# Vector products of a recurrent layer with the vector stationary, and part of a decoded weight table moved into the layer that uses it

### What is the reference?

```python
def _L1_ffn_ref(x, ...):                       # per core: x is 256 tokens x 256
    x_norm = layer_norm(x, in_gamma, in_beta)
    thought = x_norm[:, -1, :] @ agg_w + agg_b  # one vector of 256
    for _ in range(4):
        t = layer_norm(thought, pn_gamma, pn_beta)
        t = gelu(t @ d1_w + d1_b)               # d1_w 256 x 1024
        thought = thought + (t @ d2_w + d2_b)   # d2_w 1024 x 256
    broadcast = (thought @ bc_w + bc_b)[:, None, :]
    out = x + sigmoid(x @ gate_w + gate_b) * broadcast
    return layer_norm(out, out_gamma, out_beta)

def _L2_ffn_ref(x, lut, gate_idx, up_idx, down_idx):
    def _ghost_linear(x, idx, lut):
        w = lut[idx]                            # 16 table values
        return jnp.einsum('bsh,oh->bso', x, w)
    h = silu(_ghost_linear(x, gate_idx, lut)) * _ghost_linear(x, up_idx, lut)   # 256 -> 688
    return _ghost_linear(h, down_idx, lut)      # 688 -> 256
```

### What does the change do?

It has two parts. In the thoughts, the vector becomes the stationary operand, repeated over 32 columns, and the weights move, 256 columns at a time, in four column groups of the array, each group summing a quarter of the products into its own 32 partitions of a PSUM bank. The result is a row, so ACT copies the bank to SBUF (`vector_rows`), and one more small product per half (`columns`, with the constants `pick` and `total`) turns it into columns and sums the groups. `SHARES` is dealt out anew: 28 choices and 32 leaves within the thoughts in place of 38 and 44, more of both behind them, and the last 10 choices and 4 leaves in five shares within the table layer, which waits for 42 choices at its start and for all 63 before its first down product. Its gate and up products take turns in three PSUM banks in place of four. ACT's calls of `share` stand ahead of `vector_rows`, and one `meanwhile` per thought stands ahead of `share` in place of behind it.

```diff
@@ -212,9 +212,11 @@
     f1_mean = sb("f1_mean", [P, P])
     th = sb("th", [P, 8, KD])
     thb = sb("thb", [P, KD, P])
-    th_rhs = sb("th_rhs", [P, KD, 2])
+    th_rhs = sb("th_rhs", [P, KD])
+    th_both = sb("th_both", [P, KD, 16, 2])
     hidden = sb("hidden", [P, 6, HC])
     th_mean = sb("th_mean", [P, 4])
+    th_rows = sb("th_rows", [P, D])
 
     a2 = carve("a2", arena_a, {"kbd": (P, 2, BANK), "qT": (P, 2, SEQ), "oT": (P, 2, SEQ)})
     a2w = carve("a2w", arena_a, {"wq": (P, KD, D), "wout": (P, KD, D), "wkv": (DC, 2 * D), "causal": (P, L),
@@ -270,7 +272,9 @@
     units0 = [(t, half) for half in range(HALVES) for t in TILES]
     units = [(t, half) for t in TILES for half in range(HALVES)]
     bank0 = dict(zip(units0, (*ps_s, *ps_out)))
-    table_banks = (ps_x[0], ps_x[1], ps_s[1])
+    def table_bank(i):
+        return ps_x[1] if i < CHUNKS - 2 and i % 2 == 0 else ps_s[1]
+
     score_banks = {1: (ps_s[0], ps_out[0]), 2: (ps_s[0], ps_out[0], ps_out[1]), 3: ps_s}
     up_banks = score_banks[1]
 
@@ -298,10 +303,13 @@
 
     LEAF_AFTER = (-6, -7, -7, -7, -6, -2, -2, 0)
 
-    SHARES = [(0, 5), (2, 2), (3, 3), (3, 4)] + [(3, 4), (2, 4)] + [(3, 3), (1, 1), (4, 4), (2, 3)] * THOUGHTS
-    SHARES[-1] = (0, 3)
-    SHARES += [(0, 0), (3, 2), (4, 4)]
+    SHARES = [(0, 5), (2, 2), (3, 3), (3, 4)] + [(3, 4), (2, 4)] + [(2, 2), (1, 1), (2, 2), (2, 3)] * THOUGHTS
+    SHARES += [(0, 1), (3, 3), (4, 4), (5, 6)]
+    BEHIND = 5
+    SHARES += [(2, 2), (2, 2), (2, 0), (2, 0)]
     SHARES.append(tuple(n - sum(c[k] for c in SHARES) for k, n in enumerate((7 * CHUNKS, 8 * CHUNKS))))
+    FIRST_CHUNKS = -(-GU // BANK)
+    assert sum(c[0] for c in SHARES[:-BEHIND]) >= 7 * FIRST_CHUNKS
     for k in range(len(SHARES)):
         done, made = (sum(c[j] for c in SHARES[:k + 1]) for j in range(2))
         assert not done or made >= 8 * ((done - 1) // 7) + CHOICES[(done - 1) % 7][3], k
@@ -826,6 +834,36 @@
                                         start=k == 0, stop=k == chunks - 1)
                 return ins
 
+            GROUPED, WIDTH = 4, 32
+
+            def up_rows(width):
+                def mm(o):
+                    for k in range(KD):
+                        v = th_rhs[:, k:k + 1].broadcast_to([P, WIDTH])
+                        if width == 2:
+                            v = th_both[:, k].rearrange("p r f -> p (r f)")
+                        for g in range(GROUPED):
+                            ins = pe.matmul(o[g * WIDTH:(g + 1) * WIDTH, 0:D], v, f1["d1"][:, k, g * D:(g + 1) * D],
+                                            start=k == 0, stop=k == KD - 1)
+                    return ins
+                return piece(mm)
+
+            def down_rows():
+                def mm(o):
+                    for i in range(HC // GROUPED):
+                        for g in range(GROUPED):
+                            m = g * (HC // GROUPED) + i
+                            ins = pe.matmul(o[g * WIDTH:(g + 1) * WIDTH, 0:D], hidden[:, 1, m:m + 1].broadcast_to([P, WIDTH]),
+                                            f1["d2"][:, m, :], start=i == 0, stop=i == HC // GROUPED - 1)
+                    return ins
+                return piece(mm)
+
+            def columns(at, rows_of):
+
+                for half in range(KD):
+                    ins = pe.matmul(at(half), th_rows[:, half * P:(half + 1) * P], rows_of, start=True, stop=True)
+                ins.then_inc(th_mm, 1)
+
             def mean(at, src):
                 return products(at, lambda k, m: f1_mean[:, :], range(1), src, KD)
 
@@ -860,12 +898,11 @@
                 width = 2 if n == 0 else 1
                 pe.wait_ge(th_vec, vec.next())
 
-                def up(cols):
-                    return products(16, lambda k, m: f1["d1"][:, k, m * P:(m + 1) * P], cols,
-                                    lambda k: th_rhs[:, k, 0:width], KD, width)
-                up(range(0, HC // 2))
+                up = up_rows(width)
                 spread(th[:, 3, :])
-                up(range(HC // 2, HC)).then_inc(th_mm, 1)
+                moved(up)
+                columns(lambda half: small_at[:, 16:16 + width * HC].rearrange("p (g h f) -> p h g f", h=2, f=width)[:, half],
+                        f1["pick"][:, :, 0:width])
                 if n == 0:
                     output(0, values[1])
                 if n == 1:
@@ -875,8 +912,8 @@
                 if n == 0:
                     pe.wait_ge(d2_centred, 1)
                 pe.wait_ge(th_act, n + 1)
-                products(2, lambda k, m: f1["d2"][:, k, m * P:(m + 1) * P], range(KD), lambda k: hidden[:, 1, k:k + 1], HC)\
-                    .then_inc(th_mm, 1)
+                moved(down_rows())
+                columns(lambda half: small_at[:, 2 + half:3 + half], f1["total"])
                 if n == 0:
                     turned = turn_tokens(0)
                     gate(1)
@@ -970,12 +1007,12 @@
         def ffn_table():
             def gate_up(i):
                 t, n = TILES[i // IC], i % IC
-                if i >= 4:
-                    pe.wait_ge(gu_h, i - 3)
+                if i >= 3:
+                    pe.wait_ge(gu_h, i - 2)
                 r = min(P, INTER - n * P)
                 for j in range(2):
                     for k in range(KD):
-                        ins = pe.matmul(quad[i % 4][0:r, j * P:(j + 1) * P], w_gu[j][:, k, n * P:n * P + r],
+                        ins = pe.matmul(triple[i % 3][0:r, j * P:(j + 1) * P], w_gu[j][:, k, n * P:n * P + r],
                                         xnT[:, k, t * P:(t + 1) * P], start=k == 0, stop=k == KD - 1)
                 ins.then_inc(gu_full, 1)
 
@@ -988,13 +1025,14 @@
                 ins.then_inc(outs, 1)
 
             turned = turn_tokens(1)
-            pe.wait_ge(chosen, 7 * CHUNKS)
+            pe.wait_ge(chosen, 7 * FIRST_CHUNKS)
             moved(turned)
             for i in range(IC):
                 gate_up(i)
             moved(turn_tokens(0))
             for i in range(IC, IC + 2):
                 gate_up(i)
+            pe.wait_ge(chosen, 7 * CHUNKS)
             down(1)
             for i in range(IC + 2, 2 * IC):
                 gate_up(i)
@@ -1293,20 +1331,25 @@
         meanwhile()
         share()
         meanwhile()
+        def vector_rows():
+            piece(th_rows[:, :], lambda o: o[:, 0:D])
+
         for n in range(THOUGHTS):
             share()
+            vector_rows()
             share()
             act.wait_ge(th_bias, n + 1)
             act.activation(hidden[:, 1, :], hidden[:, 0, :], ACT.Gelu).then_inc(th_act, 1)
             if n == 1:
                 gate(0)
+            meanwhile()
             share()
-            meanwhile()
+            vector_rows()
             if n == 0:
                 turn_tokens(0)
                 gate(1)
+            meanwhile()
             share()
-            meanwhile()
 
         piece(a2w["kT"], lambda o: o[:, 0:2 * L].rearrange("p (c l) -> p c l", c=2))
         settled(kT_ready)
@@ -1352,7 +1394,9 @@
             act.wait_ge(gu_full, i + 1)
             if i >= 4:
                 act.wait_ge(gu_h, i - 3)
-            act.activation(sg4[0:r, i % 4, :], quad[i % 4][0:r, 0:P], ACT.Silu).then_inc(gu_silu, 1)
+            act.activation(sg4[0:r, i % 4, :], triple[i % 3][0:r, 0:P], ACT.Silu).then_inc(gu_silu, 1)
+            if i < BEHIND:
+                share()
 
         turn_tokens(1)
         for i in range(IC):
@@ -1489,9 +1533,11 @@
                 at = chunk(i)
                 n = at.stop - at.start
 
-                word = table_banks[i % 3][:, 0:n].bitcast(I32)
-                mask = table_banks[i % 3][:, 0:n].bitcast(U8).rearrange("p (n b) -> p n b", b=BITS)
+                word = table_bank(i)[:, 0:n].bitcast(I32)
+                mask = table_bank(i)[:, 0:n].bitcast(U8).rearrange("p (n b) -> p n b", b=BITS)
                 dve.wait_ge(bits_ready, i + 1)
+                if i == CHUNKS - 1:
+                    dve.wait_ge(chosen, 7 * i)
                 st.did(dve.tensor_scalar(word, idx[:, at], 0x01010101, None, ALU.bitwise_and))
                 st.wait()
                 for dst, src, bit, leaf, choice in CHOICES:
@@ -1687,10 +1733,15 @@
             st.did(dve.tensor_tensor(th[:, 3, :], th[:, 2, :], th[:, 2, :], ALU.mult))
             vec_ready()
 
-        def scaled_thought():
-
-            st.wait()
-            vec_ready(st.did(dve.tensor_tensor(th_rhs[:, :, 0], th[:, 2, :], cols[:, 3, :], ALU.mult)))
+        def scaled_thought(first=False):
+
+            st.wait()
+            if first:
+                wide = [P, KD, 16]
+                vec_ready(st.did(dve.tensor_tensor(th_both[:, :, :, 0], th[:, 2, :].unsqueeze(2).broadcast_to(wide),
+                                                   cols[:, 3, :].unsqueeze(2).broadcast_to(wide), ALU.mult)))
+            else:
+                vec_ready(st.did(dve.tensor_tensor(th_rhs[:, :], th[:, 2, :], cols[:, 3, :], ALU.mult)))
             squares()
```

(18 more changed lines are left out.)

### What did one profiled run look like?

The page is one execution under the profiler, slowest core; times in us unless marked ns, Lnnn a source line. Parts: engine busy times, 40 slices in busy tenths (PEclk is TensorE's granted clock), DMA queues, the critical chain, the costliest instruction groups (busy, mean ns, idle before and its releaser), DMA issues.

```text
span 277.9 us, 4520 instructions; the slowest of 8 cores (277.4 to 277.9 us)
## 1 busy us (share of the span) xinstructions
PE 256.5 (92%) x1698; PEld 201.7 (73%) x1698; DVE 171.1 (62%) x434; ACT 149.0 (54%) x266; POOL 62.2 (22%) x83
## 2 busy tenths in 40 slices
PE   7899999888997989999999999999978998999995
PEld 6778667546887965578998799986558773765654
DVE  3170359897575756874877987697974147652320
ACT  0434545977445555676967979865344132343431
POOL 1061335752140010525011011032230001510000
DMA  6999999998279579340021000212940000000001
GB/s 145 311 318 335 340 295 216 284 320 259 84 205 226 179 237 276 96 149 0 2 70 32 1 4 0 79 74 64 330 119 2 0 0 0 0 2 0 0 1 38
DMA packets 7063, 35.38 MB, mean 127 GB/s; under 512 B 1313, under 2 KB 2593, under 8 KB 4674
## 3 DMA queue, kind: packets, MB, share of 16 engines
q1 hardware_dynamic: 7042, 35.10, 43.0%
HBM read 34.84 MB, written 0.26 MB: 126 GB/s over the span
## 4 chain that ended last, share of the span: by engine, by line
PE 63%; DVE 17%; ACT 9%; issue 6%; POOL 4%; DVEq 0%; POOLq 0%; ACTq 0%
PE ps_out L825 9%; PE ps_out L638 6%; PE ps_piece L648 4%; PE ps_piece L590 3%; PE ps_extra L657 3%; PE ps_score L1022 3%; PE ps_out L1041 3%; PE ps_piece L564 3%; PE ps_extra L1022 2%; POOL arena_d L415 2%; PE ps_score L978 2%; PE ps_score L763 2%; PE ps_score L685 2%; PE ps_extra L978 2%; PE ps_piece L669 1%
## 5 line engine op out<-in xcount | busy, mean ns | idle before, releaser
L400 POOL TENSOR_TENSOR rstd<-var_eps,neghalf 128x1 f32<-128x1 f32 x20 | 11.5, 576 | 80.8 <-DVE var_eps L1421 78.9
L415 POOL TENSOR_TENSOR arena_d<-arena_d 96x512 f32<-96x512 f32 x16 | 20.2, 1268 | 30.9 <-DVE arena_d L1567 30.9
L406 POOL TENSOR_TENSOR attn_at<-attn_at,srec 128x512 f32<-128x512 f32 (+1 forms) x16 | 15.6, 987 | 30.4 <-DVE srec L1458 30.4
L1565 DVE TENSOR_TENSOR arena_d<-ps_extra,arena_d 96x512 f32<-96x512 f32 x16 | 10.9, 681 | 16.2 <-PE ps_extra L657 15.8
L1084 ACT ACTIVATE arena_d<-ps_piece 128x512 f32<-128x512 f32 (+1 forms) x20 | 10.1, 504 | 19.0 <-PE ps_piece L669 8.2
L1160 ACT ACTIVATE arena_a<-arena_a,first,lut_step 128x512 f32<-128x512 uint8 (+1 forms) x27 | 19.5, 773 | 0.0
L1160 ACT ACTIVATE values_at<-arena_a,first,lut_step 128x512 f32<-128x512 uint8 (+1 forms) x24 | 17.3, 759 | 0.2
L1150 ACT ACTIVATE attn_at<-attn_at 128x512 f32<-128x512 f32 (+2 forms) x20 | 10.8, 542 | 12.2 <-DVE attn_at L1451 12.2
L825 PE MATMUL ps_out<-th_rhs,arena_c 128*128 128x128 f32 x128 | 16.3, 279 | 0.4 <-DVEq L1675 0.4
L648 PE MATMUL ps_piece<-xnT,arena_a 128*128 128x256 f32 x64 | 15.4, 386 | 1.2 <-ACT c L1084 0.7
L590 PE MATMUL ps_piece<-ranks,arena_b 128*128 128x128 f32 (+1 forms) x128 | 15.3, 274 | 0.9 <-ACT ranks L1084 0.5
(11 more groups left out here) (265 smaller groups left out, 605.4 us busy)
## 6 DMA issues: line engine op xcount, KB each, us to landing
arena_b<-in_a_kcq SPq DMA_DIRECT2D x2, 2304.0 KB, 24.4
arena_b<-in_a_wq SPq DMA_DIRECT2D x4, 1024.0 KB, 7.6
arena_a<-in_a_q SPq DMA_DIRECT2D x8, 448.0 KB, 13.9
arena_b<-in_f_gu SPq DMA_DIRECT2D x1, 2304.0 KB, 9.1
arena_a<-in_f_idx SPq DMA_DIRECT2D x1, 2144.0 KB, 10.4
arena_b<-in_a_wo SPq DMA_DIRECT2D x1, 2048.0 KB, 24.6
wo_first<-in_a_wo SPq DMA_DIRECT2D x2, 1024.0 KB, 17.8
arena_b<-in_a_wo SPq DMA_DIRECT2D x2, 1024.0 KB, 6.6
```

The source lines that it names most:

```text
L400: pool.tensor_tensor(rstd[:, t:t + 1], var_eps[:, t:t + 1], neghalf[:, 0:1], ALU.pow).then_inc(rstd_ready, 1)
L406: pool.tensor_tensor(a3, a3, srec[:, i, since:until].unsqueeze(2).broadcast_to([P, until - since, L]), ALU.mult)\
L415: pool.tensor_tensor(rot[:, h % ROTS], prod_cos[:, h % 2], prod_sin[:, h % 2], ALU.add).then_inc(rotated, 1)
```

### How long did it take before?

| | before |
|---|---|
| time, median of 3 runs | 280.15 us (279.86 to 281.24) |
| the profiled execution: its time, its span | 279.73 us, 277.9 us |
| granted TensorE clock, all cores | 1.0 (0.999 on one) |
| busy share of the span: PE, DVE, ACT, POOL | 92%, 62%, 54%, 22% |
| first up product of thoughts 1 to 4 starts at | 135.4, 148.3, 159.2, 169.9 us |
| last down product of the last thought ends at | 179.4 us |
| attention 2: first scores to last output product | 197.3 to 209.7 us |
| table layer, first product at | 210.5 us |

### Faster or slower?

New time over old: 1.0691, so slower.

The changed kernel takes 299.66 us (median of 4 runs, 298.75 to 300.67) against 280.08 us: a ratio of 1.0691, 95% interval 1.0643 to 1.0738, or 19.6 us slower.

The account below looks back on a forecast made before the run. The prediction took ScalarE and PE alternating to bound the thoughts (minus 1.6 us) and ScalarE's last leaves to delay the table layer (plus 3.7); with plus 0.5, 0.8 and 0.5, together plus 3.9: 283.8 us, range 279.0 to 287.5.

Parts of the forecast that it names:

- The new products are short: In the thoughts: 16 records of the new products, twice the attention's width, were estimated at 1.2 us.
- The result now passes through ScalarE: In the thoughts: ScalarE, with leaves ahead of the result, and PE alternate, 11.1 us a thought against 10.7 before.
- The first thought drops to about 8.5 us: First of the four thoughts: its length was forecast to fall to about 8.5 us.
- the stage to 42.4: The four thoughts together: forecast at 42.4 us against 44.0, minus 1.6.
- Plus 0.5 us behind the thoughts: The gate after the thoughts: it waits on ScalarE's three trailing leaves, plus 0.5 us.
- plus 0.8 and 3.7 in attention 2: Attention 2: choices all of full width, plus 0.8 us; table layer's first product later, behind ScalarE's last leaves, plus 3.7.
- plus 0.5 in the table layer: Table layer: the choices between the gates add 0.5 us.
- PE's new gaps could instead lower its clock.: PE's new idle gaps: a possible fall of its clock, named without a size or chance of its own.
- the forecast of plus 3.9 us: Whole kernel: the summed change of all terms, plus 3.9 us, for 283.8 us.
- the likeliest case: Whole kernel: slower, chance 0.65, against faster 0.22 and same 0.13.

### Why was the prediction wrong?

The main cause of the measured outcome, 299.66 us against 280.08, is the clock of PE (TensorE). With the new products PE waits for ScalarE's copy of each result row, 13.5 us in eight waits of at most 2.8 us where it waited 0.4 us before, and behind these waits the granted clock falls from 1.00 to 0.50, so that the PE work on the chain takes up to twice as long: 16 records that take 3.70 us at full clock took 6.06. The thoughts grew from 44.1 to 55.6 us. A wait of 3.4 us ahead of the table layer did the same there: its first eight records took 2.05 us, where sixteen took 2.02 before. Putting idle matmuls into these waits, and changing nothing else, kept the clock at 1.0 and brought the kernel from 299.7 to 285.5 us; the thoughts fell to 44.7 us, and the span by 14.6 of the 20.4 us that the change had cost. Most of what was left, 3.8 us, is in attention 2, where the table layer's weights are now decoded later.

The Trainium skill, "TensorE: Matmul & The Clock Gate", in "HAM oscillation — how this bites in real kernels", describes a loop in which a wait in every step sends the clock back to the half rate each time. The traces agree: a mean clock of 0.63 to 0.78 in each of the four thoughts, and 1.00 in all of them with the waits filled.

Point by point:

- **The new products are short, 1.2 us for 16 records.** Right: 1.07 us at full clock. The four column groups do work side by side: these eight products of 256 moving columns take as long as two on the full array, the gate's (four records, 1.03 us).
- **The result now passes through ScalarE, behind leaves (the table decoding's activations), so that a thought is bound by an alternation of ScalarE and PE of 11.1 us.** Right in mechanism. At full clock, with the waits filled, the third thought took 11.0 us, the second and fourth 10.2 and 10.5. The Trainium skill, "TensorEngine Tiling (Array Packing)", section "PSUM Bottleneck", warns that after a fourfold speedup of TensorE the copy out of PSUM may become the bottleneck; the chain of waits of the filled kernel agrees only in part, as ScalarE works 4.5 us on end in that thought, of which the row copy is 0.4 us and the rest a copy of other work and the five leaves ahead of it.
- **The first thought drops to about 8.5 us, the stage to 42.4.** Mis-sized: at full clock the first thought took 12.9 us, as before the change, and the stage 44.7. The 8.5 came without working. In the first thought too the row copy stands behind five leaves, so the down products started 8.5 us after the up products where before it was 7.5. Behind them come the tokens' residual sum and norm and two choices on DVE (VectorE), which wait for the attention's output product and not for the short products, so that only 0.9 us was won there. The other three thoughts took 31.8 us together where the sum had 33.9, which hid part of the miss by luck. The terms as stated, 8.5 and three times 11.1, give 41.8 and not 42.4.
- **Plus 0.5 us behind the thoughts, plus 0.8 and 3.7 in attention 2, plus 0.5 in the table layer.** Close: at full clock plus 0.2, 3.8 and 0.7. DVE's last choice ahead of the residual sum did wait for the second of ScalarE's six last leaves, as forecast; with the table decoding dealt out anew and the old products kept, that wait was 2.81 us. The other 0.8 in attention 2 did not show.
- **"PE's new gaps could instead lower its clock."** This is the step that failed. The clock's fall stood as an aside and the sum put it at nothing, while it took every PE term at the full-clock durations of the kernel before. The same sum had ScalarE's five leaves and row copy at 4.2 us beside up products of 1.2 us, some 3 us of waiting for PE in each thought, so the fall was there to be priced. At full clock the forecast of plus 3.9 us compares with a measured plus 5.6 (285.49 against 279.93 us); the clock added the other 14.

The direction was forecast, but from the smaller part of the loss; the size was not, and the likeliest case assumed a clock that the forecast waits did not leave standing. The two parts of the change are not additive. The new products with the old deal of the table decoding cost 22 us, the new deal with the old products 6.7, and both together 19.6: the new deal takes three leaves out of each thought, which shortens the waits that the products create from 19.0 to 13.5 us.

### What carries over to other kernels?

Making the busiest engine faster is worth something only where the next in line keeps up: here the products of each thought gave PE over 4 us, and a copy that queued behind five leaves on ScalarE took them. When a sum has PE waiting where it was dense before, give the PE work behind each wait a price at the half clock too, and forecast both sums. To tell a lost clock from a lengthened chain, put idle matmuls into the waits: the order of the dependent work stays, and the clock column says which it was. Dealing still fewer leaves into the thoughts, the other way to shorten the waits, was not tried.

### What did the runs show of the hardware that was not expected?

In the changed kernel no wait in the thoughts was longer than 2.78 us, and the clock fell in each of them. With the row copies put ahead of ScalarE's leaves it fell already in the first thought, to a mean of 0.71 between 138 and 142 us, behind a wait of 1.37 us that followed two short groups of products (1.07 and 0.61 us).

Eight fp32 products on 32 stationary columns in four column groups, 256 columns moving, took 1.07 us at full clock and 1.94 us at the half clock. They replace 16 products of 128 columns on full-width weights, which took about 4 us.
